# Identity added to the attention probabilities, matmul sweeps ordered by tile parity, and new orders at the attention's beginning and in the last tile

### What does this kernel compute?

```
def attn(x):                      # x: (b, c, l)
    q = transpose(x, (2, 0, 1))
    scores = einsum('lnc,lmc->lnm', q, q) / sqrt(c)
    prob = softmax(scores, axis=-1)
    msg = einsum('lnm,lmc->lnc', prob, q)
    return x + transpose(msg, (1, 2, 0))
def ffn(x, w_gate, w_up, w_down):
    gate, up = (x/128) @ w_gate.T, (x/128) @ w_up.T
    inter_q = trunc(clip(silu(gate) * up * 128, -128, 127)).astype(int8)
    return trunc(clip((inter_q @ w_down.T) * 128, -128, 127)).astype(int8)
x = x + 0.5 * ffn(layernorm(x))
x = x + attn(layernorm(x))
x = x + 0.5 * ffn(layernorm(x))
```

### What was edited?

The softmax multiplies by the reciprocals and adds the identity in the same operation, now four of 128 x 128, so the message matmul yields h plus the message; all separate additions of h go. In a block that isn't the program's first, an even inner tile takes both high sweeps and then both low ones, an odd one both low and then both high; the last tile keeps its order. At the attention's beginning both first scores come before any value is turned, the second mask comes before the first softmax, two of the four late h tiles are written later, and step 0's messages are multiplied before step 2's scores. In the last tile of each FFN ScalarE reads the second half of the last down tile before it halves tile 2, and VectorE doubles both halves before it adds tile 2.

```
-        def add_h(eng, s, j, sts):      # x_res += h_res, 128 x 512 a tile
# softmax (DVE)
-                nc.vector.tensor_tensor(probs[b][:, :, :], probs[b][:, :, :],
-                                        inv[...].broadcast_to([P, GR, P]), ALU.mult)
+                for g in range(GR):
+                    last = nc.vector.scalar_tensor_tensor(probs[b][:, g, :], probs[b][:, g, :], inv[:, b, g:g + 1],
+                                                          ident[:, :], ALU.mult, ALU.add)
# gate_up (PE)
                 elif first:
                     sweeps = [(gate, hi), (gate, lo), (up, hi), (up, lo)]
+                elif i % 2:
+                    sweeps = [(gate, lo), (up, lo), (gate, hi), (up, hi)]
+                elif i == IT - 1:
+                    sweeps = [(gate, hi), (gate, lo), (up, lo), (up, hi)]
                 else:
-                    sweeps = [(gate, hi), (gate, lo), (up, lo), (up, hi)]
+                    sweeps = [(gate, hi), (up, hi), (gate, lo), (up, lo)]
# attend (PE)
                 turn_probs(k, b)
-                if not (isinstance(k, int) and k == 0):
-                    turn_values(k + 1, 1 - b)
-                scores(k + 2, b)
-                messages(k, b)
+                turn_values(k + 1, 1 - b)
+                if isinstance(k, int) and k == 0:
+                    messages(k, b)
+                    scores(k + 2, b)
+                else:
+                    scores(k + 2, b)
+                    messages(k, b)
# before the steps (PE)
-            first_scores_and_values(0, 0)
-            first_scores_and_values(1, 1)
+            first_scores(0, 0)
+            first_scores(1, 1)
+            turn_values(0, 0)
# before the steps (ACT)
-            keep_values(0, 0)
             exps(0, 0)
+            keep_values(0, 0)
# end_of_last (ACT)
                 keep_down_part(f, blk, 0)
+                keep_down_part(f, blk, 1)
                 halve_down(blk, 2)
-                keep_down_part(f, blk, 1)
# end_of_last (DVE)
-                add_down(blk, 2, last_tile(2))
+                double_down_part(f, blk, 0)
                 if attention_next:
                     h_add_eps(1)
-                double_down_part(f, blk, 0)
                 double_down_part(f, blk, 1)
+                add_down(blk, 2, last_tile(2))
+                add_down_part(f, blk, 0)
                 if attention_next:
                     h_stats_of_last(2)
                     h_aggregate_last(2)
-                add_down_part(f, blk, 0)
...
-                    for st in range(ST):
+                    for st in range(2):
                         h_apply_last(st)
# attend (DVE)
-                if isinstance(k, int) and k == 0:
-                    add_h(nc.vector, s, NB - 1, range(ST))
-                    dve.wait_ge(s.h_added, NT)
# before the steps (DVE)
             mask_scores(0, 0)
-            add_h(nc.vector, s, NB - 2, range(2))
+            mask_scores(1, 1)
             softmax(0, 0)
-            mask_scores(1, 1)
-            add_h(nc.vector, s, NB - 2, range(2, ST))
+            for st in range(2, ST):
+                h_apply_last(st)
# first FFN (POOL)
-                add_h(nc.gpsimd, s, j - 1, range(ST))
```

More of the change, by code:

```diff
@@ L72, in __init__ @@
         self.h_done = sem(f"{program}_h_done")
-        self.h_added = sem(f"{program}_h_added")
         self.half_inter = sem(f"{program}_half_inter")
@@ L290, in steps_of_attention @@
             attend(NK - 3, 1)
-        def add_h(eng, s, j, sts):
[L294 to L298, removed]
         def read_verdict(m, eng):
@@ L575, in scores, with first_scores @@
                 last.then_inc(s.scores_ready, 1)
-            def first_scores_and_values(k, b):
+            def first_scores(k, b):
                 pe.wait_ge(s.grouped, CC * (k + 1))
@@ L583, in first_scores_and_values @@
                         last = scores_of(k, b, c, g, c == 0 and g == 0, c == CC - 1 and g == GR - 1)
-                    if c == CC - 1:
-                        last.then_inc(s.scores_ready, 1)
-                    turn_value(k, b, c)
+                last.then_inc(s.scores_ready, 1)
             def turn_value(k, b, c):
@@ L863, in scalar_program @@
             blocks(act, 0, ffn_block)
+            exps(0, 0)
             keep_values(0, 0)
-            exps(0, 0)
             steps_of_attention(act, attend)
@@ L1189, in softmax @@
                 dve.wait_ge(s.sum_inv, k + 1)
-                nc.vector.tensor_tensor(probs[b][:, :, :], probs[b][:, :, :],
-                                        inv[:, b, :].rearrange("p (g a) -> p g a", a=1).broadcast_to([P, GR, P]),
-                                        ALU.mult).then_inc(s.probs_ready, 1)
+                for g in range(GR):
+                    last = nc.vector.scalar_tensor_tensor(probs[b][:, g, :], probs[b][:, g, :], inv[:, b, g:g + 1],
+                                                          ident[:, :], ALU.mult, ALU.add)
+                last.then_inc(s.probs_ready, 1)
             def add_message(k, c, batches):
```

### Where does the old version spend its time?

How to read it: one execution, slowest core, us unless ns; L and a number is a source line. 1 busy time by engine, 2 the same in 40 slices (tenths; PEclk the granted TensorE clock), 3 DMA queues, 4 the chain that set the end, 5 groups by cost and what they waited for, 6 DMA issues and landing times.

```text
span 487.9 us, 7734 instructions
## 1 busy us (share of the span) xinstructions
PE 469.6 (96%) x2434; PEld 296.9 (61%) x2442; DVE 312.7 (64%) x650; ACT 350.1 (72%) x652; POOL 83.8 (17%) x144
## 2 busy tenths in 40 slices
PE   6999999999999999999799899999999999999994
PEld 3666646565566566656799656656565565656652
DVE  6456668777777857669987954555545645554434
ACT  3898777888787878875656456686677676776674
POOL 4332801432052302122311101000100010000000
PEclk9999999999999999999989999999999999999998
DMA  8992431221022200000000000002000200020002
GB/s 282 356 323 79 116 117 45 64 84 42 22 77 73 59 1 0 1 1 1 1 0 2 2 0 0 1 14 74 1 1 0 86 1 0 0 87 0 2 1 91
DMA packets 22468, 25.74 MB, mean 53 GB/s; under 512 B 2464, under 2 KB 12960, under 8 KB 22432
## 3 DMA queue, kind: packets, MB, share of 16 engines
q1 hardware_dynamic: 22432, 25.30, 16.4%
HBM read 21.10 MB, written 4.19 MB: 52 GB/s over the span
## 4 chain that ended last, share of the span: by engine, by line
PE 85%; DVE 6%; ACT 5%; issue 2%; DMA 1%; SPq 0%; ACTq 0%; DVEq 0%
PE bank L485 64%; PE bank L502 12%; PE bank L418 3%; PE bank L615 2%; PE bank L397 1%; PE bank L565 1%; DMA stage<-in_L_ffn_w_up_dram 1%; ACT stage L830 1%; DVE doubled L945 1%; ACT inter L718 1%; PE bank L592 1%; DVE x_res L297 1%; PE bank L605 1%; ACT signs L720 1%; ACT t_xhi L676 1%
## 5 line engine op out<-in xcount | busy, mean ns | idle before, releaser
L954 DVE SCALAR_TENSOR_TENSOR inter<-bank,up_scale,inter 128x512 f32<-128x512 f32 (+1 forms) x86 | 64.5, 751 | 97.5 <-PE bank L485 89.9
L945 DVE SCALAR_TENSOR_TENSOR doubled<-signs,inter 128x512 int16<-128x512 int8 (+1 forms) x116 | 80.5, 694 | 52.0 <-ACT signs L720 26.3
L485 PE MATMUL bank<-t_xhi,t_wup 128*128 128x512 f32 (+1 forms) x348 | 110.7, 439 | 0.0
L485 PE MATMUL bank<-t_xhi,t_wgate 128*128 128x512 f32 (+1 forms) x348 | 97.8, 402 | 0.8 <-ACT t_xhi L676 0.8
L693 ACT ACTIVATE signs<-inter 128x512 int8<-128x512 f32 (+1 forms) x86 | 54.0, 628 | 50.8 <-DVE inter L954 50.1
L485 PE MATMUL bank<-t_xlo,t_hgate 128*128 128x512 f16 (+1 forms) x348 | 90.2, 382 | 0.0
L485 PE MATMUL bank<-t_xlo,t_hup 128*128 128x512 f16 (+1 forms) x348 | 89.4, 379 | 0.0
L699 ACT ACTIVATE ints<-doubled 128x512 int8<-128x512 int16 (+1 forms) x116 | 72.7, 627 | 15.7 <-DVE doubled L945 15.5
L485 PEld LDWEIGHTS bank<-t_xhi,t_wup 128*128 128x128 f32 (+1 forms) x348 | 64.8, 186 | 20.4
L485 PEld LDWEIGHTS bank<-t_xhi,t_wgate 128*128 128x128 f32 (+1 forms) x348 | 63.7, 186 | 16.4 <-ACT t_xhi L676 1.1
L686 ACT ACTIVATE inter<-bank,silu_scale 128x512 f32<-128x512 f32 (+1 forms) x88 | 59.9, 681 | 19.0 <-PE bank L485 16.2
(11 more groups left out here) (104 smaller groups left out, 497.1 us busy)
## 6 DMA issues: line engine op xcount, KB each, us to landing
stage<-in_L_ffn_w_gate_dram SPq DMA_DIRECT2D x20, 256.0 KB, 5.5
stage<-in_L_ffn_w_up_dram SPq DMA_DIRECT2D x20, 256.0 KB, 3.9
stage<-in_L_ffn_w_down_dram SPq DMA_DIRECT2D x20, 256.0 KB, 4.6
out_dram<-x_res SPq DMA_DIRECT2D x15, 256.0 KB, 2.0
x_res<-in_L_attn_x_dram SPq DMA_DIRECT2D x3, 1024.0 KB, 9.5
x_res<-in_L_attn_x_dram SPq DMA_DIRECT2D x4, 256.0 KB, 3.7
stage<-in_L_ffn_w_gate_dram SPq DMA_DIRECT2D x2, 192.0 KB, 5.6
stage<-in_L_ffn_w_up_dram SPq DMA_DIRECT2D x2, 192.0 KB, 4.9
```

What stands on the lines that cost most here:

```text
L485: last = nc.tensor.matmul(to[0:isz[i], 0, :], w[:, k, P * i:P * i + isz[i]], m.xt[part][:, k, :], start=(opens and k == 0), stop=(closes a ...
L945: nc.vector.scalar_tensor_tensor(doubled[0:n, p, :], signs[0:n, p, :], -0.5, inter[0:n, p, :], ALU.mult, ALU.add).then_inc(s.doubled, 1)
L954: nc.vector.scalar_tensor_tensor(inter[0:n, i % 2, :], bank[UP_BANK + i % 2][0:n, 0, :], up_scale[0:n, i:i + 1] if m.ternary else 2.0, int ...
```

### What were the times without the change?

| | before |
|---|---|
| median of 3 runs (lowest to highest) | 489.87 us (488.67 to 490.67) |
| the profiled execution's own time | 489.7 us |
| its span | 487.9 us |
| busy: PE, ACT, DVE, POOL | 469.6, 350.1, 312.7, 83.8 us |
| share of the chain that ended last: PE L485 (FFN gate and up) | 64% |
| the same: DVE L297 (h added to x_res) | 1% |
| VectorE idle before it adds down tile 2 to x_res at 482.20 us, until ScalarE's integers | 0.76 us |

### Did it help?

The kernel now needs 0.62% less time.

| | before | changed |
|---|---|---|
| median (lowest to highest), 8 runs each | 489.52 us (488.67 to 491.35) | 486.54 us (486.05 to 487.79) |
| ratio, 95% interval | | 0.9938 (0.992 to 0.9957) |
| the profiled execution's own time, its span | 489.7, 487.9 us | 487.4, 485.6 us |
| busy: PE, ACT, DVE, POOL | 469.6, 350.1, 312.7, 83.8 us | 467.7, 345.2, 310.7, 67.7 us |

The kernel became 0.6% faster, 2.98 us by the medians. The profiled execution of the changed kernel is one of its longer ones, so the traces are compared stage by stage and not by their spans.

What follows compares the result with a forecast made beforehand. TensorE was taken to bound nearly the whole program, waiting for VectorE and ScalarE only at the attention's beginning and the FFNs' ends. Terms: -2.1 + 0.15 - 1.1 - 0.3 = -3.35 us, giving 486.5 us, range 484.6 to 488.4.

Steps and rivals of the forecast that it cites:

- Attention's beginning: Attention steps 0 to 2: without the additions of h, step 2 begins near 244.9 instead of 247.0 us, 2.1 us saved.
- slow messages of step 1: Attention step 1: sixteen message matmuls took 3.21 us, against 1.95 us in a later step; step 1 should run without a stall.
- New orders there: Attention's beginning: the values, exponentials and groupings moved there fit beside the rest; no separate gain was given.
- Attention's end: End of the attention, where there is little slack for the longer softmax: 0.15 us lost.
- the price of the four small operations: Softmax in later attention steps: four small operations instead of one of 0.69 us cost VectorE 0.2 to 0.3 us more.
- Sweeps: Seven FFN blocks: 6 instead of 11 changes from high to low a block, at 0.03 us each, 1.1 us saved.
- ScalarE did not fall behind: FFN tiles, rival: ScalarE falls behind, TensorE waits 0.06 us in 76 tiles, time near 492.5 us; slower by over 0.5%: 0.05.
- Last tile: End of the second FFN: VectorE works in the 0.76 us it had waited, 0.3 us saved; in the first FFN nothing.

### Why was the prediction right, and where single terms were off?

The forecast was 486.5 us (484.6 to 488.4), the time 486.54 us; before took 489.52 us. The main cause of the gain is that the attention no longer adds h to x_res: VectorE's four additions (3.31 us) had held the messages of step 0 in their PSUM banks, TensorE sat idle 1.88 us, and in the traced execution most of the work behind ran at 1.2 GHz. With the identity in the softmax and the additions removed, and nothing else changed, the distance from the first scores to attention step 3 fell from 24.59 to 21.99 us; the whole change brought 21.73 us. The new order of the sweeps is the second cause. Alone they are worth about the same in the medians: 488.63 us with the identity (ratio 0.9977, 0.9961 to 0.9994) and 488.72 us with the sweeps (0.9976, 0.9959 to 0.9994), against 489.90 us; the identity's figure includes the 0.54 us that it costs at the attention's end.

- **Attention's beginning, forecast -2.1 us: right in mechanism.** Step 2 came 2.4 us earlier against the first scores (19.18 to 16.79 us), and step 3 another 0.5 us, because step 2 had also run slowly behind the idleness (5.41 us against 4.94 us). The forecast took the slow messages of step 1 into account, but did not name the clock and counted only as far as step 2's beginning. The size also hangs on the execution: with eight idle matmuls in the wait and the additions kept, the clock stayed at 2.4 GHz and the distance was 23.44 us, so about 1.15 of the 2.86 us is clock. Of 28 executions of the kernel before, 14 had a mean granted clock of 0.993 or lower and took 490.3 us on average, the other 14 took 489.1 us. If a low mean stands for a fall of the clock here, as it does in the eight traces, half of them had not paid that part. None of the changed kernel's eight executions had a low mean, so the average gain is estimated at 2.86 - 0.6 = 2.3 us.
- **New orders there, forecast as fitting beside it: 0.26 us in the traces, not settled in the time.** At full clock they bring 0.26 us (21.99 against 21.73 us). With the identity and the new orders, but the old sweeps and last tile, the kernel took 489.25 us, with the identity alone 488.63 us; in the trace of the former the clock fell after 1.99 us of idleness ahead of step 0's probabilities, and the distance was 23.24 us. The changed kernel with the old orders put back took 487.71 us, against 486.54 us, with intervals of the two ratios that meet. The two comparisons point opposite ways, and whether the orders make such falls rarer or more frequent was not settled.
- **Attention's end, forecast +0.15 us: wrong in size, +0.54 us.** The step that failed is the price of the four small operations. They were put at 0.2 to 0.3 us above one of 0.69 us; they take 1.14 us, 0.45 more. In a steady step that is hidden, as forecast (4.89 us a step before and after), but at the end two softmaxes follow each other. All four traces that have the new softmax show 24.40 or 24.41 us from step 3 to the second FFN, the four without it 23.87 or 23.88 us. The Trainium skill, VectorE: DVE Perf Modes, section "The TRN2 errata — SBUF-src ops pay a fixed extra latency per instruction", gives (N + 151) / 0.96 ns for a float32 tensor_tensor addition of N columns, 0.69 us for 512. Carried over to the new operation, which also multiplies, it gives an estimate of 1.16 us for four of 128. The traces agree, with 0.69 us for the old operation and 1.14 us for the four new ones.
- **Sweeps, forecast -1.1 us: right.** The forecast put a change from a high to a low sweep (fp32r to fp16 matmuls) at 0.03 us. Five fewer in a block made the blocks 39.49 us instead of 39.65; five of the seven blocks stand whole in the chain of waits, and the distances across the other two fit. The kernel with the sweeps alone took 488.72 us against 489.90 us. With the identity alone, and so without GpSimd's additions, the blocks kept 39.65 us. ScalarE did not fall behind: TensorE has no idleness inside a block.
- **Last tile, forecast -0.3 us: wrong, nothing.** VectorE's last addition does end 0.63 us sooner after the last down product (2.87 instead of 3.50 us), more than forecast, but the span's end doesn't follow: 4.72 us behind that addition on average instead of 3.75. Alone, the new order took 490.18 us against 489.80 us (ratio 1.0007, 0.9993 to 1.0020). The step that failed is that time saved before the last addition shortens the span: the forecast stopped at the last addition and left out the stores. The new order also issues the 256 KB store of tile 2 by 0.27 us later, and the end came 4.98 to 5.69 us behind that store in either order; that this store and the queue behind it set the end fits all eight profiles, but was not isolated.

The sum again, by measured terms: -2.3 + 0.54 - 1.1 + 0 = -2.9 us, measured -2.98 us. The terms had errors both ways: the attention's end cost 0.4 us more than forecast and the last tile gave 0.3 us less, the attention's beginning some 0.2 us more. The forecast took 3.35 us off 489.87 us, 0.37 us more than the measured gain, and the kernel before took 489.52 us beside the changed one, 0.35 us less than that start. That the median was met within 0.1 us is luck; that it lay well inside the range is not, as the two largest terms were right.

### What carries over to other kernels?

When a short idle stretch of TensorE is removed, read the granted clock behind it and follow the chain until both traces run at the same pace, not only to the next wait; and look at how often the clock falls over several executions, since one profile shows one case. Splitting an operation into small ones has a price for each (here 0.45 us for three more, 0.15 us each), and even where it hides in the steady loop it shows where the pipeline drains. Work saved before the last stores has to be followed to the end of the span: here the last addition ended 0.63 us sooner and the time did not change.

### What was unexpected of the hardware?

- After only 1.88 us of idleness TensorE's work began at full clock and then ran at 1.2 GHz for some 3 us: sixteen message matmuls took 3.21 us instead of 1.95 us. It stands in all three traces that have this wait without other work in it, with 3.21, 2.65 and 2.50 us for the sixteen. It seems not to happen in every execution: in the kernel before, the mean granted clock was 0.993 or lower in 14 of 28. The same 1.99 us of idleness was followed by a low clock in the profile of one kernel and by full clock in that of another.
- Filling the idleness with eight unused matmuls kept the clock and brought the time from 489.90 to 489.17 us, although they compute nothing.
- Going from fp32r to fp16 matmuls and back costs about 0.03 us together: five fewer of each made a block 0.16 us shorter. The starts in the trace put it at the change to fp16; no run changed the one without the other.
